# Layer 2's band transfers issued from GpSimd, and SyncE's stores and reads of the skewed rows in another order

**Profiler page.** The page is one execution under the profiler, slowest core; times in us unless marked ns, Lnnn a source line. Parts: engine busy times, 40 slices in busy tenths (PEclk is TensorE's granted clock), DMA queues, the critical chain, the costliest instruction groups (busy, mean ns, idle before and its releaser), DMA issues. The chain is left out here.

```text
span 543.3 us, 8589 instructions; the slowest of 8 cores (530.2 to 543.3 us)
## 1 busy us (share of the span) xinstructions
PE 456.6 (84%) x2948; PEld 327.7 (60%) x2948; DVE 312.3 (57%) x802; ACT 272.0 (50%) x661; POOL 70.1 (13%) x139
## 2 busy tenths in 40 slices
PE   3899999999997998972727876878859999999995
PEld 2476676666883798841514654555725666776665
DVE  1689989988746458365327556466326477720205
ACT  3466677766557466512227556566455222244440
POOL 2115423343220022124000000000010000000000
PEclk9999999999999989985767779787977999999998
DMA  5949000000005400029998988968873710000000
GB/s 130 256 106 325 3 22 19 21 20 1 21 21 149 143 0 1 1 53 234 194 164 184 188 190 175 191 153 192 233 237 97 150 17 1 1 5 0 1 0 21
DMA packets 67593, 53.24 MB, mean 98 GB/s; under 512 B 7807, under 2 KB 63147, under 8 KB 67243
## 3 DMA queue, kind: packets, MB, share of 16 engines
q1 hardware_dynamic: 67326, 52.67, 40.4%
q0 software_dynamic: 192, 0.01, 0.0%
q10 hardware_dynamic: 32, 0.01, 0.0%
HBM read 32.94 MB, written 19.66 MB: 97 GB/s over the span
## 5 line engine op out<-in xcount | busy, mean ns | idle before, releaser
L1752 ACT ACTIVATE c_prob<-c_pS,c_low 128x128 f32<-128x128 f32 (+1 forms) x64 | 34.1, 533 | 44.4 <-DVE c_low L1656 44.3
L2237 ACT ACTIVATE d_hid<-d_pX 128x512 f32<-128x512 f32 x32 | 18.9, 599 | 44.8 <-PE d_pX L2306 44.8
L2357 PE MATMUL d_pY<-d_probT,d_vz 128*128 128x512 f32 (+3 forms) x128 | 37.8, 439 | 0.0
L1858 PE MATMUL c_pS<-k_terms,q_terms 128*128 128x128 bf16 (+1 forms) x64 | 22.2, 352 | 18.5 <-ACT c_prob L1752 18.5
L1656 DVE CUSTOM_DVE_ANT_0 c_pS<-c_pS,c_rel 128x128 f32<-128x128 f32 (+1 forms) x32 | 11.3, 376 | 45.3 <-DMA c_rel<-rel_dram 34.2
L1864 PE MATMUL c_pT<-c_ident,c_prob 128*128 128x128 f32 x160 | 34.2, 319 | 2.1 <-ACT c_probT L1759 1.4
L2254 ACT ACTIVATE d_probT<-d_pX 128x512 f32<-128x512 f32 (+1 forms) x48 | 21.8, 526 | 24.2 <-PE d_pX L2350 24.2
L2317 PE MATMUL d_pX<-d_wdown,d_hid 128*128 128x128 f32 x256 | 33.3, 279 | 0.0
L2306 PE MATMUL d_pX<-d_xnT,wup 128*128 128x512 f32 x64 | 31.7, 608 | 0.2 <-ACT d_hid L2237 0.2
L2317 PEld LDWEIGHTS d_pX<-d_wdown,d_hid 128*128 128x128 f32 x256 | 30.6, 192 | 1.9 <-issue 1.0
L2357 PEld LDWEIGHTS d_pY<-d_probT,d_vz 128*128 128x128 f32 x128 | 23.0, 190 | 12.9 <-issue 7.6
(11 more groups left out here) (443 smaller groups left out, 1141.2 us busy)
## 6 DMA issues: line engine op xcount, KB each, us to landing
band_dram<-c_prob SPq DMA_DIRECT2D x32, 144.0 KB, 4.0
rel_dram<-c_by_place SPq DMA_DIRECT2D x16, 256.0 KB, 5.4
c_band<-band_dram SPq DMA_DIRECT2D x16, 256.0 KB, 5.0
c_rel<-rel_dram SPq DMA_DIRECT2D x26, 144.0 KB, 4.1
x_all<-x SPq DMA_DIRECT2D x8, 256.0 KB, 5.5
rel_dram<-a_cleared_rows SPq DMA_DIRECT2D x4, 512.0 KB, 6.7
band_dram<-a_cleared_rows SPq DMA_DIRECT2D x4, 512.0 KB, 6.9
ln_rows<-a_ln SPq DMA_DIRECT2D x8, 256.0 KB, 2.3
```

The source lines that it names most:

```text
L1752: act.activation(prob[:, h % 3, at_prob(n):at_prob(n) + k_of(n)], pS[:, n % SB, 0:k_of(n)], ACT.Exp, bias=low[:, n:n + 1], scale=-1.0, acc ...
L1858: pe.matmul(pS[:, n % SB, 0:k], qs[:, h, t * P:k], ks[:, h, 0:k], start=True, stop=True).then_inc(scored.sem, 1)
L2357: last = pe.matmul(pY[:, h // HH, u * P:S], v_at(u, h), probT[:, h % 3, at:at + S - u * P], start=(h % HH == 0 and u == 0), stop=(h % HH = ...
```

**Timings so far.**

| what | value |
|---|---|
| time, median of 3 runs | 547.36 us (544.94 to 549.76) |
| profiled execution: its time | 545.07 us |
| profiled execution: span of the slowest core (core 7) | 543.3 us (530.2 to 543.3 over the cores) |
| busy, share of the span | PE 84%, DVE 57%, ACT 50%, POOL 13% |
| granted TensorE clock, core 7 | 0.916 |
| DMA engines busy, 315 to 330 us | 0.87, 184 GB/s |

**Computes.**

```python
idx = jnp.arange(T)
rel = jnp.tril(idx[:, None] - idx[None, :])
rk = embk[rel]
rv = embv[rel]
att = jnp.einsum('bhtd,bhsd->bhts', q, k) * scale + jnp.einsum('bhtd,tsd->bhts', q, rk)
att = jnp.where(causal[None, None], att, -jnp.inf)
att = jax.nn.softmax(att, axis=-1)
y = jnp.einsum('bhts,bhsd->bhtd', att, v) + jnp.einsum('bhts,tsd->bhtd', att, rv)
...
return y @ w_proj
```

**Change tried.** The stores and reads of the band (`send_band`, `read_band`) are issued by GpSimd instead of SyncE: for each head the three stores, then, once they have landed, the read. SyncE keeps the stores and reads of the skewed rows; it issues the read of head k - 1 ahead of the store of head k, where it was the other way round. The loads of layer 3's weights, which SyncE issues last, now wait for the last exponentials by a wait of their own. The sizes of all transfers, the buffers and the work of the other engines stay as they are.

```diff
-                def send_band(k):
-
-                    if k >= SLOTS:
-                        sp.wait_ge(*of_head(band_read, k - SLOTS))
-                    sp.wait_ge(*exp_made.at(NT * (k + 1)))
-                    for rows, tiles, cols in windows():
-                        whole = prob[rows, k % 3, :]
-                        band_of_prob = bass.AP(whole.tensor, whole.offset + tiles.start * STEP + cols.start,
-                                               [list(whole.ap[0]), [STEP, tiles.stop - tiles.start], [1, cols.stop - cols.start]])
-                        sp.dma_start(straight(band_dram, k)[rows, tiles, cols], band_of_prob).then_inc(band_sent[k % SLOTS].sem, 16)
-
-                def read_band(h):
-
-                    sp.wait_ge(*of_head(band_sent, h))
-                    if h >= 3:
-                        sp.wait_ge(*bandT_ready.at(h - 2))
-                    sp.dma_start(band[:, h % 3, :, :], skewed(band_dram, h)).then_inc(band_read[h % SLOTS].sem, 16)
-
...
-                for k in range(2, HN + LEAD + 2):
+                for k in range(2, HN + 1):
+                    if k <= HN:
+                        read_rel(k - 1)
                     if k < HN:
                         send_rel(k)
-                    if k <= HN:
-                        read_rel(k - 1)
-                    if 0 <= k - LEAD - 1 < HN:
-                        send_band(k - LEAD - 1)
-                    if 0 <= k - LEAD - 2 < HN:
-                        read_band(k - LEAD - 2)
+                sp.wait_ge(*exp_made.at(ITEMS))
                 for dst, src in weights3:
                     sp.dma_start(dst, src).then_inc(kept.layer3_read, 16)
...
+                def send_band(k):
+
+                    if k >= SLOTS:
+                        pool.wait_ge(*of_head(band_read, k - SLOTS))
+                    pool.wait_ge(*exp_made.at(NT * (k + 1)))
+                    for rows, tiles, cols in windows():
+                        whole = prob[rows, k % 3, :]
+                        band_of_prob = bass.AP(whole.tensor, whole.offset + tiles.start * STEP + cols.start,
+                                               [list(whole.ap[0]), [STEP, tiles.stop - tiles.start], [1, cols.stop - cols.start]])
+                        pool.dma_start(straight(band_dram, k)[rows, tiles, cols], band_of_prob).then_inc(band_sent[k % SLOTS].sem, 16)
+
+                def read_band(h):
+
+                    pool.wait_ge(*of_head(band_sent, h))
+                    if h >= 3:
+                        pool.wait_ge(*bandT_ready.at(h - 2))
+                    pool.dma_start(band[:, h % 3, :, :], skewed(band_dram, h)).then_inc(band_read[h % SLOTS].sem, 16)
+
+                for k in range(HN):
+                    send_band(k)
+                    read_band(k)
```

**Effect.** New time over old: 1.036, so slower.

The changed kernel takes 573.6 us (median; 548.6 us before on the same chip), 1.036 of before, 95% interval 1.023 to 1.048. On a second chip it was 1.044 of before (1.030 to 1.057). In some executions the cores of one die are slower at a lower granted clock: medians take in all executions, ratios and intervals only the undisturbed ones, and the kernel that moves little of the band is read by cores 4 to 7 alone, because cores 0 to 3 were disturbed in its profiled execution.

What follows compares the result with a forecast made beforehand. The prediction took GpSimd's serial round trip of band stores, landing and read, 8.5 us a head against 6.8, to bound layer 2: over 12 heads about 20 us more on 547.4, so 567 us, between 539 and 604.

Steps and rivals of the forecast that it cites:

- The sum: Layer 2's heads: (8.5 - 6.8) x 12 heads, about 20 us more on 547.4 us.
- SyncE's circle: SyncE's queue, layer 2: read waits for the store's landing, 5.4 us, plus 1.87 us of issuing: 7.3 us a head.
- GpSimd's circle: GpSimd's queue, layer 2: band stores must land before the read, issued before the next stores: 8.5 us a head.
- ScalarE waiting for GpSimd: Layer 2: the probability buffer is three deep, so ScalarE's exponentials wait once GpSimd lags; no size of its own.
- The way to the other side: Layer 2: faster landings, neither cycle binds, head about 6.0 us, kernel about 537 us; faster by over 1% had chance 0.26.

**Why the prediction was right.**

The prediction was 567 us, slower; 573.6 us came (548.6 us before, ratio 1.036). Its reason, that each of the two new orders puts a transfer's landing in a row with the next head's issue, a circle that comes round once per head, is the main cause of the measured outcome: of some 24 us that the profiled execution lost, undoing both orders gave back 14.5 us among the heads when the executions of two chips are compared, and 11.7 us on one chip (there layer 3's weights were moved as well). That the number came so near is in part luck. The sum priced twelve heads, (8.5 - 6.8) x 12 = 20 us. These twelve heads lost 14.6 us (a head took 8.0 us instead of 6.8, mean of the cores); 6.2 us more were lost in the heads around them and 4.7 us behind the last, for which the sum had nothing.

- **SyncE's circle.** The prediction had a head's read wait for its store's landing with the next store behind it, 5.4 + 1.87 = 7.3 us a head; the sum did not use it. It is the one that set the pace. The trace of the changed kernel shows this wait as 79.5 us in 13 heads, where the kernel before has 0.3 us. From a store's issue to the next read 6.1 us pass and from there to the next store 2.0 us (mean of the eight cores' timelines, heads 3 to 13), together 8.1 us, and a head takes 8.0. With the new order of SyncE alone, all else as before, the two are 5.0 and 2.1 us, a head takes 7.1 us, and the kernel took 550.0 us, 1.015 of before. So the circle was right, and its landing was priced too low: the 5.4 us are those of one core's page, while the mean of the eight cores' medians between 285 and 365 us is 6.3 us before and 6.1 us in the changed kernel. With the store put ahead of the read again and GpSimd as in the changed kernel, the heads fell from 126.3 to 112.0 us, as far as with both orders undone (111.8 us).
- **GpSimd's circle.** Stores, landing, read, then the next stores were put at 2 x 0.52 + 6.9 + 0.52 = 8.5 us, and this was the whole sum. In the middle heads of the slowest core it took 1.85 + 6.33 + 0.75 = 8.9 us, but over the heads it came round early more often than not: in the repeat of the changed kernel GpSimd's stores still waited for the exponentials in 7 heads, 8.0 us on one core. The 6.9 us came from six transfers of 8 rows at another place; the changed kernel's band stores landed in 5.1 us on its page. So 8.5 us fits the measured 8.0 by luck. This order still costs. With only GpSimd's read moved one head later, the heads fell from 126.3 to 116.2 us: SyncE's wait stayed, but its store's landing and the next read's issue were 5.4 us apart instead of 6.1, and a head took 7.4 us. Why the store lands sooner then was not tested. And with SyncE's order undone alone, GpSimd's circle is the slower one, falls behind and is paid after the last head: 27.5 us from the last exponentials to layer 3 instead of 16.4. So undoing either order alone left the time at 1.04 and 1.03 of before, although the heads had fallen by 14.3 and 10.1 us.
- **ScalarE waiting for GpSimd.** The prediction had the exponentials wait for the probability buffer once GpSimd lags. The changed kernel does not show it: of the 75.1 us that ScalarE idled ahead of them, 74.9 ended with VectorE.
- **A term that the sum did not have.** Layer 3's weights stood behind the last head's band in one queue; on SyncE alone they start at the last exponentials and run beside the band that GpSimd moves. With the weights held until the last band had been read, the stretch after the heads fell from 22.4 us to 16.7 us, against 16.4 us before. With both orders undone and the weights held as well, the kernel took 551.9 us, 1.017 of before, where the changed kernel took 569.9 us, 1.044, on the same chip: 11.7 us among the heads and 4.6 us after them.
- **The way to the other side was wrong in its base.** It held that with no circle binding a head would fall to 6.0 us and the kernel to 537 us. With both orders undone and the weights last the heads take 110.6 us, 5 us more than before, and the kernel 1.017 of before. Another circle is left, which the prediction did not have and the kernel before has too: a head's exponentials, ScalarE's copies behind them, the store that waits for these copies, the read behind that store and its landing, which starts the head after the next. So it comes round once in two heads. The waits in it are on the traces: SyncE waited for the copies 19.9 us before and 50.4 us with both orders undone and the weights last (slowest cores), and VectorE for the rows. From a head's start to that read's issue 6.8 us pass before and 6.4 us in the other kernel, from the read's issue to the head that it starts 7.0 and 8.0 us (mean of the cores, heads 4 to 14). So the read is what became slower: its 144 KB parts land in 5.9 us (mean of the cores' medians, 285 to 365 us) instead of 4.7, although the store lands sooner, in 5.3 us instead of 6.3. With only 16 columns of the band moved, the read took 5.8 us from its issue to the head, and the kernel 533.6 us, 0.987 of before, so GpSimd's issuing is not the limit; the read is slow beside the band's bytes. The Trainium skill, in DMA: Bandwidth & Descriptors, under "Issuing engines are not separate DMA queues", says that transfers of all issuing engines run on the same 16 DMA engines and interleave there; the traces agree, by these landings. That the one queue had kept the rows' read ahead of the band, which is wanted three heads later, is the likely reason for its 4.7 us. How much of the last 5 us this makes was not measured by itself: the attempt to keep the two apart by a wait put a wait of 92.0 us on GpSimd and took 1.080 of before.

**What to carry to other kernels.**

When a transfer is followed by the transfer that reads it back, count issue, landing and the next issue as one circle, and see whether the next item's first transfer stands behind the wait; a store issued ahead of the wait (or a read left for one item later) opens the circle at no cost in bytes. Take a landing from all cores: the page's one core had 5.4 us for the store, the mean of the eight was 6.3. When several circles are near each other in length, the trace tells which one binds: its engine waits for the landing in every item and for nothing else. Undoing one then shows the next; read the stretches, and undo both. Moving transfers to a second issuing engine did not make them faster here, and it drops the order of the one queue: look which load or read had stood in front, and which bulk load had stood behind.

**What the runs showed of the hardware that was not expected.**

Issues from GpSimd grew less with the rows than was feared: 0.64 us for a band's store and 0.75 us for the read of 256 KB (medians), where its transfers of 8 rows took 0.52 us; SyncE took 0.59 and 0.40 us for the same store and read. With the wait for landings gone, 64 such issues were no limit: the heads took 96.4 us with little of the band. The page's count of packets fell from 67593 to 53513 for the same 53.24 MB when the band moved to GpSimd; why was not looked into.
